# Softmax probabilities transposed by DMA within SBUF, and the feed-forward stage begun inside the last attention slot

## The chip, the cores and the metric

The kernel runs on the 8 cores of one Trainium2 chip. The batch of 32 sequences is split four to a core; the cores exchange nothing. The metric is device time in microseconds (us) of the slowest core. TensorE (PE) multiplies matrices, VectorE (DVE) and ScalarE (ACT) do elementwise work and move results out of PSUM, GpSimd (POOL) does small column arithmetic and issues accumulating loads, SyncE (SP) only issues DMAs. Each engine works through its own list of instructions in order and waits on semaphores that others raise.

## The reference

For a sequence x (2048 tokens, 1024 features), with one attention head:

```
w = softmax(causal(x Wq (x Wk)^T / 32));  a = layernorm(x + w (x Wv))
h = bit_linear(a, w1)          # 4096 hidden; a quantized per token to 8 bit, w1 to -1/0/1
h = silu(depthwise_conv1d(h, 3 taps along the tokens) + conv_b)
y = layernorm(a + bit_linear(h, w2))
```

The ternary weights are scaled by the mean magnitude of w1 and w2, the tokens by their own largest magnitude.

## The kernel before

**Attention.** After a head that builds M = Wq Wk^T, `T` = 64 slots run per core (`NTT`), 16 (`NT`) for each of the four sequences; slot t handles 128 queries, and i = t mod 16 is its place in the sequence. PE does in slot t: `scores(t)` (L582) into PSUM banks 0 to 3; the "fillers" of `slot_order` (L58), that is transposes of the probabilities of the slot before (`T`), two halves of V for this slot and two units of Q for the next 512 tokens, all through a ring of two PSUM banks (6 and 7) that ACT empties (`ring_out`, L979); then `values(t-1)` (L612), which multiplies the transposed probabilities PT by V. In the first slot of a sequence V comes behind `values`. In the last four slots there is no Q left. DVE does in slot t `softmax(t)` (mask, row maximum), `token_quant(t-2)`, a ternary piece of weight in part of the slots, then `attention_out(t-1)` (evicts banks 4 and 5 and takes the statistics of the norm). POOL turns these into a scale (`normal`), ACT applies it (`x_norm`, L991). ACT computes exp into Pb (L1064).

**The transposes.** `p_transposes(t, g)` (L599) turns up to eight 128 x 128 blocks of Pb by matmuls with an identity into a ring bank, and ACT copies the bank to PT (L986). A slot has i+1 blocks, one group for i < 8 and two above: 544 blocks and 96 groups in all. Group 0 of slot t-1 is done right behind `scores(t)`, group 1 right ahead of `values(t-1)`.

**SP** issues per slot: the load of x for the residual (L323), pieces of weight to be made ternary and the store of finished ones (`load_piece`, L301, which waits for the piece two before it), and the store of the quantized tokens of slot t-2 (`store_xq`, L314, which waits for DVE). In slots 24 to 31 two pieces are handled, and the load of the second waits for ACT's magnitudes (L958), the last work of ACT in the slot.

**Feed-forward.** 16 units of 512 tokens, 16 steps each, one pair of hidden blocks a step. PE does `F1` of step n (L672) and, 24 steps later, `F2` (L693). `F1` results pass DVE (`pair_out`, L829; two `taps` passes, L877; `maxima`, L897) and ACT (first tap, silu, magnitude). For each pair of the first unit a product with token 0 alone (L664) is scaled by `first_token` on DVE (L820) into the carry that POOL's `fill` (L430) puts ahead of the convolution's window.

**The turn from the one to the other.** After slot 63 comes a last pass (t = 64) with the transposes of slot 63 and `values(63)`. Only then SP waits for everything, stores a row of zeros, loads the tokens of units 0 and 1 by transposing DMAs from DRAM (`load_xq`, L341; XQ), token 0 likewise, and then w1 (`load_w1`, L336). `F1` of step 0 needs all three. DVE's loop has `attention_out(63)` and `unit_scales(0)` ahead of it, and `token_quant(63)` in step 0.

Of the kernel before, what the change touches and what calls it, by code (L numbers as in the profile page):

```python
# [13 lines left out]
OP = mybir.AluOpType  # L14
# [106 lines left out]
def build_program():  # L121
# [15 lines left out]
    d_idb = dram("identb", [128, 128], BF16, "ExternalInput")  # L137
# [18 lines left out]
    identB = SB("identB", 128, BF16)  # L156
# [5 lines left out]
    onlyb = SB("onlyb", 4, F32)  # L162

# [36 lines left out]
    assert oL + 32768 <= nc.sbuf_top, (oL + 32768, nc.sbuf_top)  # L200
# [27 lines left out]
    xq0 = at("xq0", [128, ND * 16], BF16, oE + 14400)  # L228
# [7 lines left out]
    def bank(b, n=1):  # L236
# [4 lines left out]
        "vCast aCast vInit vS vL vU vE vT vM vF vQ vSx vC0 vTern vMean "  # L241
        "aHead aRing aS aN aTap aSilu aSx aSq aMax aYe aY1 aY2 aY aAbs "
        "gInit gFill gSave gN gM gY").split()
    S = {n: es.enter_context(nc.semaphore(n)) for n in stage_sems}
    NSLOT = {"c": 5, "wq": 4, "wk": 4, "wv": 1, "xt": 8, "xr": 2, "x2o": 2, "xqo": 2, "xqz": 1, "xq0": 1, "xqi": 2,
             "pl": 2, "pst": 2, "w1": 8, "w2": 8, "ob": 4, "yo": 4}
# [3 lines left out]
    def slot(kind, n):  # L250

        k = NSLOT[kind]
        return DS[kind][n % k], 16 * (n // k + 1)

# [23 lines left out]
    with es, nc.Block() as block:  # L278

        @block.sync  # L280
        def _(e):
# [10 lines left out]
            for n, (dst, src) in enumerate(((identB, d_idb), (identF, d_idf), (maskf, d_mask),  # L292
                                            (convw, d_cw), (convb, d_cb))):
                e.dma_start(dst[:, :], src).then_inc(DS["c"][n], 16)
# [23 lines left out]

            next_piece = 0
            for t in range(NTT):  # L320
                if t >= 2:
                    w.wait_ge(S["vL"], 5 * (t - 2) + 2)
                e.dma_start(xres[t % 2][:, :], d_x[t * 128:(t + 1) * 128, :]  # L323
                            ).then_inc(slot("xr", t)[0], 16)
                if t == 0:
                    w.wait_ge(*slot("xt", 1))
                    load_piece(0)
                for _u in slot_pieces(t):
                    next_piece += 1
                    load_piece(next_piece)  # L330
                if t >= 2:
                    store_xq(t - 2)
            load_piece(len(PIECES) + 1)
            store_xq(NTT - 2)

            def load_w1(P):  # L336
                if P >= 8:
                    w.wait_ge(S["pF1"], P - 7)
                e.dma_start(w1r[P % 8][:, :], d_w1q[P % NP]).then_inc(slot("w1", P)[0], 16)

            def load_xq(u):  # L341

                if u == LASTU:
                    w.wait_ge(DS["xqz"][0], 16)
                for t in range(4 * u + 3, min(4 * u + 5, NTT)):
                    w.wait_ge(*slot("xqo", t))
                if u >= 2:
                    w.wait_ge(S["pF1"], NP * (u - 1))
                e.dma_start_transpose(XQ[u % 2][:, :].rearrange("p (c t) -> p c t", t=512),  # L349
                                      d_xq[512 * u + 1:512 * u + 513, :]  # L350
                                      ).then_inc(slot("xqi", u)[0], 16)

            def load_w2(n):

                if n >= 8:
# [3 lines left out]

            w.wait_ge(S["pA"], 3 * NT)  # L360
            w.wait_ge(*slot("pst", 14))
            w.wait_ge(*slot("pst", 15))
            e.dma_start(d_xq[NTT * 128:NTT * 128 + 1, :].rearrange("o (p k) -> (o p) k", k=8),
                        carry[:, 0:4].bitcast(BF16)).then_inc(DS["xqz"][0], 16)
            load_xq(0)
            w.wait_ge(S["vTern"], 96)
            e.dma_start_transpose(xq0[:, :].rearrange("p (c t) -> p c t", t=16), d_xq[0:16, :]
                                  ).then_inc(DS["xq0"][0], 16)
            load_xq(1)
            for n in range(7):  # L370
                load_w1(n)
            for n in range(STEPS):
                if n + 7 < NPAIR:
                    load_w1(n + 7)
                if n == 1:
                    store_xq(NTT - 1)
# [21 lines left out]
        def _(e):  # L398
            w = Waits(e)
            e.memset(carry[:, :], 0.0).then_inc(S["gInit"], 1)  # L400
            ov = onlyb[:, :].rearrange("p (c k) -> p c k", k=2)
# [15 lines left out]
            w.wait_ge(S["gInit"], 4)  # L417
# [12 lines left out]
            def fill(P):  # L430
# [7 lines left out]
                if P < NP:  # L438
                    w.wait_ge(S["vC0"], P + 1)
# [72 lines left out]
        def _(e):  # L512
# [53 lines left out]
            w.wait_ge(DS["c"][1], 16)  # L566

            def fillers(units):
                for u in units:
                    if u[0] == "T":  # L570
                        p_transposes(*u[1:])
                        continue
# [26 lines left out]
            def p_transposes(t, g):  # L599
                i = t % NT  # L600
                r = RA[("T", t, g)]
                w.wait_ge(S["aS"], t + 1)
                if r >= 2:
                    w.wait_ge(S["aRing"], r - 1)
                b = bank(6 + r % 2).bitcast(BF16)
                for c in range(min(8, i + 1 - 8 * g)):
                    k = 8 * g + c
                    mm = e.transpose(b[:, c * 128:(c + 1) * 128],  # L608
                                     Pb[t % 2][:, k * 128:(k + 1) * 128], identB[:, :])
                mm.then_inc(S["pRing"], 1)  # L610

            def values(t):  # L612
                i = t % NT
                w.wait_ge(*evicted(("T", t, 0)))
# [4 lines left out]
                for c in range(i + 1):  # L619
                    if c == 8:  # L620
                        w.wait_ge(*evicted(("T", t, 1)))
# [6 lines left out]
            for t in range(NTT + 1):  # L628
# [5 lines left out]
                fillers(before)  # L634
                if t >= 1:
                    values(t - 1)
                fillers(behind)

            for what, k in steps_b():
                if what in ("F1", "sx", "Tm", "bc"):  # L640
# [12 lines left out]
                elif what == "F1":  # L653
# [3 lines left out]
                    if u == 0:  # L657
# [3 lines left out]
                        w.wait_ge(S["vC0"], k - 1)  # L661
# [55 lines left out]
        def _(e):  # L717
# [13 lines left out]
            for n in range(2, 5):  # L731
                w.wait_ge(DS["c"][n], 16)
# [86 lines left out]

            def first_token(P):  # L820

                w.wait_ge(S["pC0"], P + 1)
                w.wait_ge(S["aSx"], 1)
                w.wait_ge(S["gInit"], 4)
                e.tensor_scalar(carry[:, :].rearrange("p (c k) -> p c k", k=2)
                                [:, 2 * P:2 * P + 2, 1], bank(6 + P % 2)[:, 0:2], sx0, None,
                                OP.mult).then_inc(S["vC0"], 1)
# [84 lines left out]
            for t in range(NTT + 1):  # L912
# [6 lines left out]
                for kind, m in slot_pieces(t):  # L919
                    if kind == "Q":  # L920
                        ternary(m)
                if t >= 1:
# [4 lines left out]
            w.wait_ge(S["gInit"], 1)  # L927
            w.wait_ge(S["vMean"], 8)
            unit_scales(0)
            for n in range(STEPS):  # L930
# [20 lines left out]
        def _(e):  # L951
# [27 lines left out]
            def ring_out(u):  # L979

                src = ring_bank(u)
                if u[0] == "T":
                    _T, t, g = u
                    cnt = min(8, t % NT + 1 - 8 * g)
                    w.wait_ge(S["pA"], t - 1)
                    e.copy(PT[t % 2][:, 1024 * g:1024 * g + 128 * cnt],  # L986
                           src.bitcast(BF16)[:, 0:128 * cnt]).then_inc(S["aRing"], 1)
                else:
                    project(u, src, "aRing")
# [61 lines left out]
            for t in range(NTT + 1):  # L1051
                before, behind = slot_order(t)
                units = before + behind
                early = 2
# [16 lines left out]
                for kind, m in slot_pieces(t):  # L1071
                    if kind == "A":
                        magnitudes(m)
            w.wait_ge(DS["c"][3], 16)
            w.wait_ge(DS["c"][4], 16)
            x_norm(NTT - 1)

            def token_scales(u):
# [3 lines left out]
                if u == 0:  # L1082
                    e.copy(sx0, bank(2 * half)[:, 0:1])
# [8 lines left out]

            token_scales(0)
            for n in range(STEPS + 2):
                if n < NPAIR:
# [11 lines left out]
                if n == 0:  # L1107
                    x_store(NTT - 1)
# [48 lines left out]
def _consts():  # L1157
    identb = np.eye(128, dtype=ml_dtypes.bfloat16)
# [3 lines left out]
    return identb, identf, maskf  # L1162
# [39 lines left out]
```

## Time and profile before

| | |
|---|---|
| time, three runs | 3421.32, 2891.37, 3220.61 us; median 3220.61 |
| the profiled execution | 2892.56 us, its span 2891.0 us |
| PE / DVE / ACT / POOL busy | 97% / 79% / 58% / 18% of the span |
| chain that ended last | PE 88%, DVE 5%, issue 3% |
| granted TensorE clock, by core | 0.988 to 0.990 |

Busy shares are means over stages with different limits. The head takes until about 68 us, attention until 1004 us, the feed-forward stage the rest. Times of rows count from the span's start; the profile is that of the slowest core (core 2).

### The profile page before, as it was taken

The page shows a single profiled execution, that of the slowest core. Times are in us where ns is not written, and L with a number is a line of the kernel's source. Part 1 is how long each engine was busy: PE and PEld are TensorE (multiplying, and loading weights), DVE is VectorE, ACT ScalarE, POOL GpSimd, SP SyncE. Part 2 cuts the span into 40 slices and gives each one's busy share as a digit, 9 for nine tenths or more (in the row PEclk, how much of TensorE's full clock was granted, in tenths as well). Part 3 has the DMA queues.
Part 4 walks back from the last instruction along what each step waited for, and adds up shares of the span by engine and source line. Part 5 has one row for each costly group of instructions (what it writes and reads, how often), then busy time and mean ns, then how long its engine had stood idle before and what let it go on. Part 6 is the DMA issues. An engine that isn't in the chain of part 4 may idle for free.

```text
span 2891.0 us, 45902 instructions; the slowest of 8 cores (2886.0 to 2891.0 us)
## 1 busy us (share of the span) xinstructions
PE 2794.0 (97%) x13745; PEld 1303.5 (45%) x13745; DVE 2276.2 (79%) x2913; ACT 1666.2 (58%) x2331; POOL 533.3 (18%) x1049
## 2 busy tenths in 40 slices
PE   7999999999999977999999999999999999999997
PEld 2444444444444433444444444444444444444443
DVE  0554666686687779998988989989989989989880
ACT  3554554433343356566666667666766666666653
POOL 0100100010000001122222223222223222222221
PEclk9999999999999988999999999999999999999999
DMA  9854667565454343366466565556556555655546
GB/s 211 246 181 140 214 212 222 171 217 171 127 186 171 124 111 88 106 167 172 139 175 172 142 166 164 155 155 174 157 156 156 160 168 148 169 169 145 146 140 181
DMA packets 256788, 475.14 MB, mean 164 GB/s; under 512 B 86160, under 2 KB 102800, under 8 KB 248224
## 3 DMA queue, kind: packets, MB, share of 16 engines
q1 hardware_dynamic: 212112, 352.65, 39.3%
q0 software_dynamic: 26000, 52.43, 11.5%
q10 hardware_dynamic: 18432, 67.12, 6.0%
q8 instruction: 114, 1.87, 0.3%
q14 instruction: 130, 1.06, 0.1%
HBM read 381.91 MB, written 92.28 MB: 164 GB/s over the span
## 4 chain that ended last, share of the span: by engine, by line
PE 88%; DVE 5%; issue 3%; DMA 1%; ACT 1%; SPq 1%; POOL 0%; DVEq 0%; ACTq 0%; POOLq 0%
PE ps L693 29%; PE ps L672 27%; PE ps L592 8%; PE ps L623 8%; PE ps L529 7%; PE ps L520 7%; DVE H L892 2%; DVE hs L839 1%; PE ps L608 1%; DMA wst<-wk 1%; DVE HQ L872 1%; PE ps L536 1%; SPq L349 0%; PE ps L705 0%; DVE small L801 0%
## 5 line engine op out<-in xcount | busy, mean ns | idle before, releaser
L672 PE MATMUL ps<-XQ,w1r 128*128 128x512 bf16 x4096 | 936.0, 382 | 8.3 <-DVE hs L839 8.1
L693 PE MATMUL ps<-w2r,HQ 128*128 128x512 fp8e4 x4096 | 923.9, 379 | 3.8 <-ACT ob L1013 3.5
L892 DVE SCALAR_TENSOR_TENSOR H<-hs,convw,H 128x512 f32<-128x512 f32 (+1 forms) x1024 | 699.0, 744 | 0.9 <-ACT H L1104 0.3
L672 PEld LDWEIGHTS ps<-XQ,w1r 128*128 128x128 fp8e4 x4096 | 401.8, 98 | 494.0 <-issue 25.5
L693 PEld LDWEIGHTS ps<-w2r,HQ 128*128 128x128 bf16 x4096 | 401.0, 98 | 482.6 <-issue 7.7
L1127 ACT ACTIVATE H<-H,convb 128x512 f32<-128x512 f32 x512 | 340.4, 712 | 341.9 <-DVE H L892 341.5
L839 DVE TENSOR_TENSOR hs<-ps,sxb 128x1024 f32<-128x1024 f32 x256 | 311.9, 1218 | 114.7 <-PE ps L672 112.0
L1104 ACT ACTIVATE H<-hs,convw 128x512 f32<-128x512 f32 x512 | 338.8, 709 | 66.7 <-DVE hs L839 31.2
L445 POOL COPY hs<-carry 128x4 f32<-128x4 f32 x192 | 171.3, 892 | 957.8 <-DVE H L892 957.8
L905 DVE TENSOR_TENSOR macc<-macc,abuf 128x1024 f32<-128x1024 f32 x240 | 292.1, 1217 | 4.9 <-ACT abuf L1137 4.8
L872 DVE TENSOR_TENSOR HQ<-H,sqb 128x2048 int16<-128x2048 f32 x128 | 291.9, 2280 | 2.9 <-ACT sqb L1091 2.8
L986 ACT COPY PT<-ps 128x1024 bf16<-128x1024 bf16 (+4 forms) x96 | 73.3, 764 | 359.9 <-PE ps L608 359.9
L1137 ACT ACTIVATE abuf<-H 128x1024 f32<-128x1024 f32 x240 | 253.7, 1057 | 34.6 <-ACT H L1127 0.6
L592 PE MATMUL ps<-XT,QT 128*128 128x512 bf16 (+3 forms) x1280 | 245.8, 347 | 0.8 <-ACT QT L972 0.8
L623 PE MATMUL ps<-V,PT 128*128 128x512 bf16 x1088 | 245.3, 379 | 1.1 <-DVE x2b L787 1.1
L529 PE MATMUL ps<-XT,M 128*128 128x512 bf16 x1024 | 232.2, 379 | 4.1 <-ACT V L972 2.7
L520 PE MATMUL ps<-Wv,XT 128*128 128x512 bf16 x1024 | 231.8, 379 | 0.3 <-ACT PT L986 0.2
L592 PEld LDWEIGHTS ps<-XT,QT 128*128 128x128 bf16 x1280 | 120.6, 98 | 122.1 <-issue 1.3
L421 POOL TENSOR_SCALAR small<-small 128x1 f32<-128x1 f32 x64 | 14.5, 227 | 869.0 <-DVE small L794 869.0
L801 DVE TENSOR_REDUCE small<-x2b 128x1 f32<-128x1024 f32 x64 | 78.1, 1220 | 115.2 <-ACT x2b L995 115.2
L787 DVE SCALAR_TENSOR_TENSOR x2b<-ps,small,xres 128x1024 f32<-128x1024 f32 x64 | 82.2, 1284 | 104.8 <-PE ps L623 104.0
L623 PEld LDWEIGHTS ps<-V,PT 128*128 128x128 bf16 x1088 | 105.1, 98 | 122.5 <-issue 2.0
(89 smaller groups left out, 2116.9 us busy)
## 6 DMA issues: line engine op xcount, KB each, us to landing
w2r<-w2q_s SPq DMA_DIRECT2D x512, 256.0 KB, 3.1
w1r<-w1q_s SPq DMA_DIRECT2D x256, 256.0 KB, 2.7
xres<-x SPq DMA_DIRECT2D x64, 512.0 KB, 4.3
stage<-w1t SPq DMA_DIRECT2D x32, 1024.0 KB, 7.1
x_s<-x2b ACTq DMA_DIRECT2D x64, 512.0 KB, 3.8
stage<-w2t SPq DMA_DIRECT2D x32, 1024.0 KB, 6.5
ob<-x_s POOLq DMA_DIRECT2D x64, 512.0 KB, 7.9
y<-ob ACTq DMA_DIRECT2D x64, 512.0 KB, 3.6
```

The costliest lines, as they stand in the source:

```text
L520: mm = e.matmul(bank(b), XT[s % 2][:, cd * T + i * 128:cd * T + (i + 1) * 128], Wv[:, cd * D + h * 512:cd * D + (h + 1) * 512], start=(cd ...
L529: mm = e.matmul(bank(b), M[:, cd * D + ce * 128:cd * D + (ce + 1) * 128], XT[s % 2][:, cd * T + sb * 512:cd * T + (sb + 1) * 512], start=( ...
L592: mm = e.matmul(ps[:, kb * 512:kb * 512 + n], QT[t // 4 % 2][:, ce * 512 + iq * 128:ce * 512 + (iq + 1) * 128], XT[s % 2][:, ce * T + kb * ...
L623: mm = e.matmul(bank(4 + h), PT[t % 2][:, c * 128:(c + 1) * 128], V[:, c * D + h * 512:c * D + (h + 1) * 512], start=(c == 0), stop=(c == i))
L672: mm = e.matmul(bank(2 * half + c), w1r[k % 8][:, cd * 256 + c * 128:cd * 256 + (c + 1) * 128], XQ[u % 2][:, cd * 512:(cd + 1) * 512], sta ...
L693: mm = e.matmul(bank(4 + 2 * q + h), HQ[:, c * 512 + tok:c * 512 + tok + 128], wc[:, h * 512:(h + 1) * 512], start=(c == 0), stop=(c == NH ...
L839: e.tensor_tensor(hv[:, :, 2:514], bank(2 * half, 2).rearrange("p (c k) -> p c k", k=512), sxb[u % 2][:, :].unsqueeze(1).to_broadcast([128 ...
L872: e.tensor_tensor(hi.rearrange("p (c k) -> p c k", k=512), h4, sqb[:, :].unsqueeze(1).to_broadcast([128, 4, 512]), OP.mult).then_inc(S["vQ ...
L892: e.scalar_tensor_tensor(o[:, 0:m], hv[:, c * 514 + k:c * 514 + k + m], convw[:, 3 * ch + k:3 * ch + k + 1], o[:, 0:m], OP.mult, OP.add).t ...
L905: e.tensor_tensor(macc[:, :], macc[:, :], abuf[P % 2][:, :], OP.max).then_inc(S["vM"], 1)
L1104: e.activation(hslot(q), hv[:, c * 514:c * 514 + 512], AF.Copy, scale=convw[:, 3 * ch:3 * ch + 1]).then_inc(S["aTap"], 1)
L1127: e.activation(o, o, AF.Silu, bias=convb[:, ch:ch + 1]).then_inc(S["aSilu"], 1)
```

## The change

The matmul transposes, their ring units and the identity are removed. SP issues in their place, for each slot, one or two transposing DMAs from Pb to PT (both in SBUF), in the queue ahead of `store_xq`, after a wait for exp of that slot. `values(t)` waits for their landing in two halves; exp of slot t waits for those of slot t-2. In slots 50, 51 and 52 SP issues `load_xq(0)`, token 0 with `load_xq(1)`, and the first seven loads of w1. `values(63)` moves behind `F1` of step 0; on DVE `unit_scales(0)` moves to slot 63, `attention_out(63)` and `token_quant(63)` into steps 0 and 1; on ACT `x_norm(63)` and `x_store(63)` into steps 0 and 1. `first_token` moves from DVE to ACT, one step ahead. The row of zeros comes from a small tile of its own.

```diff
 def slot_order(t):
-    first = [("T", t - 1, g) for g in range(groups((t - 1) % NT))] if 1 <= t <= NTT else []
     v = [("V", t, h) for h in range(2)] if t < NTT else []
     q = [("Q", t // 4 + 1, 2 * (t % 4) + k) for k in range(2)] if t // 4 + 1 < NTT // 4 else []
-    fill = q if t % NT == 0 and t else v + q
-    before = first[0:1] + fill + first[1:2]
-    return before, (v if t % NT == 0 and t else [])
+    if t % NT == 0 and t:
+        return q, v
+    return v + q, []
...
+            def transpose_p(t):
+                i = t % NT
+                w.wait_ge(S["aS"], t + 1)
+                if t >= 2:
+                    w.wait_ge(S["pA"], t - 1)
+                for g in range(groups(i)):
+                    n = min(8, i + 1 - 8 * g)
+                    e.dma_start_transpose(
+                        PT[t % 2][:, 1024 * g:1024 * g + 128 * n].rearrange("p (c k) -> p c k", k=128),
+                        Pb[t % 2][:, 1024 * g:1024 * g + 128 * n]
+                    ).then_inc(DS[f"pt{g}"][t % 2], 16)
...
                 for _u in slot_pieces(t):
                     next_piece += 1
                     load_piece(next_piece)
+                transpose_p(t)
                 if t >= 2:
                     store_xq(t - 2)
+                if t == 3 * NT + 2:
+                    load_xq(0)
+                elif t == 3 * NT + 3:
+                    e.dma_start_transpose(xq0[:, :].rearrange("p (c t) -> p c t", t=16),
+                                          d_xq[0:16, :]).then_inc(DS["xq0"][0], 16)
+                    load_xq(1)
+                elif t == 3 * NT + 4:
+                    for n in range(7):
+                        load_w1(n)
...
             def values(t):
-                w.wait_ge(*evicted(("T", t, 0)))
+                w.wait_ge(*transposed(t, 0))
...
             for what, k in steps_b():
+                if what == "F1" and k == 1:
+                    values(NTT - 1)
...
             for n in range(STEPS):                      # DVE
-                if n < NP:
-                    first_token(n)
                 if n < NPAIR:
                     pair_out(n)
                 if n == 0:
+                    attention_out(NTT - 1)
+                if n == 1:
                     token_quant(NTT - 1)
...
                     L = 128 * (t % NT + 1)              # ACT, exp
                     w.wait_ge(S["vS"], 3 * t + 3)
+                    if t >= 2:
+                        w.wait_ge(*transposed(t - 2, 0))
+                        if groups((t - 2) % NT) > 1:
+                            w.wait_ge(*transposed(t - 2, 1))
...
             token_scales(0)
+            first_token(0)
             for n in range(STEPS + 2):
+                if n + 1 < NP:
+                    first_token(n + 1)
```

## Rows read from the trace of the kernel before

**Rows 1.** Busy time by stretch: PE, PEld, DVE, ACT, POOL; granted clock, DMA share, GB/s.
```profile
760.00:1004.00 244.00, 241.45 (x1282) 116.89 (x1281) 178.88 (x281) 94.85 (x139) 17.99 (x51) 1.00 0.43 153
1004.00:1040.00 36.00, 16.07 (x104) 7.58 (x103) 11.63 (x21) 4.44 (x7) 1.61 (x6) 0.67 0.68 162
1040.00:1100.00 60.00, 47.32 (x380) 22.81 (x379) 59.91 (x86) 45.57 (x63) 3.98 (x24) 0.97 0.18 54
```

**Rows 2.** Groups of instructions by line: the transposes on PE.
```profile
L608 PE MATMUL ps<-identB,Pb 128*128 128x128 bf16 x544 | 45.9, 219 | 0.0
```

**Rows 3.** PE in order of time, end of attention: start, duration, line; [idle before <-releaser].
```profile
984.41 0.61 PE L608 MATMUL ps<-identB,Pb 128*128 128x128 bf16 x8
984.86 3.63 PE L520 MATMUL ps<-Wv,XT 128*128 128x512 bf16 x16
...
988.72 6.64 PE L623 MATMUL ps<-V,PT 128*128 128x512 bf16 x30
...
997.31 7.07 PE L623 MATMUL ps<-V,PT 128*128 128x512 bf16 x32 [1.07 <-DVE x2b L787]
1008.49 1.30 PE L649 MATMUL ps<-identF,small 128*128 128x128 f32 x5 [4.11 <-DVE small L817]
1025.61 0.56 PE L664 MATMUL ps<-xq,w1r 128*128 128x1 bf16 x16 [15.81 <-DMA w1r<-w1q_s]
...
1036.55 3.61 PE L672 MATMUL ps<-XQ,w1r 128*128 128x512 bf16 x16
```

**Rows 4.** DVE in order of time, end of attention and first steps.
```profile
998.59 0.21 DVE L794 BATCH_NORM_AGGREGATE small<-st12a 128x2 f32<-128x12 f32 x1
...
1033.70 1.21 DVE L801 TENSOR_REDUCE small<-x2b 128x1 f32<-128x1024 f32 x1
...
1036.30 0.69 DVE L809 TENSOR_SCALAR xq<-ytmp 128x1024 bf16<-128x1024 f32 x1
...
1038.17 2.73 DVE L892 SCALAR_TENSOR_TENSOR H<-hs,convw,H 128x512 f32<-128x512 f32 x4
...
1050.05 0.21 DVE L825 TENSOR_SCALAR carry<-ps,small 128x2 f32<-128x2 f32 x1
1050.18 1.21 DVE L839 TENSOR_TENSOR hs<-ps,sxb 128x1024 f32<-128x1024 f32 x1
```

**Rows 5.** POOL and ACT in order of time: norm scale, norm, first tap.
```profile
1000.13 0.26 POOL L427 TENSOR_SCALAR small<-small 128x1 f32<-128x1 f32 x1 [0.18 <-POOL small L424]
...
1000.49 1.24 ACT L995 ACTIVATE x2b<-x2b,small 128x1024 f32<-128x1024 f32 x1 [2.62 <-POOL small L427]
...
1038.41 1.34 ACT L1104 ACTIVATE H<-hs,convw 128x512 f32<-128x512 f32 x2 [3.15 <-DVE hs L839]
```

**Rows 6.** Transposing DMAs and weight pieces: SP's issue (ns in the second), landing.
```profile
1014.02 1.21 SPq L367 DMA_TRANSPOSE xq<-xq_s  x1
...
L349 SPq DMA_TRANSPOSE XQ<-xq_s x16: 3990/6428/7675, 1006.3 to 2570.0; - x16
...
DMA to landing us min/median/max: 6.1/9.2/10.4
...
xq<-xq_s SPq DMA_TRANSPOSE x1, 2.7
...
stage<-w2t SPq DMA_DIRECT2D x32, 1024.0 KB, 6.5
```

**Rows 7.** In order of time, slots 15 and 31: end of exp, issues, values.
```profile
289.61 0.20 ACT L1064 ACTIVATION_READ_ACCUMULATOR Pb<-ps,small 128x1 f32 x1
...
302.12 7.07 PE L623 MATMUL ps<-V,PT 128*128 128x512 bf16 x32
...
515.11 15.59 SPq L311 DMA_DIRECT2D stage<-w1t  x2
...
538.42 7.07 PE L623 MATMUL ps<-V,PT 128*128 128x512 bf16 x32
```

**Rows 8.** PE in order of time, slot 53 (i = 5).
```profile
834.40 1.89 PE L529 MATMUL ps<-XT,M 128*128 128x512 bf16 x8 [0.79 <-ACT V L972]
```

More of the change, by code:

```diff
@@ L162, in build_program @@
     onlyb = SB("onlyb", 4, F32)
+    zrow = SB("zrow", 8, BF16)
     psums = SB("psums", 32, F32)
@@ L253, in slot, with transposed @@
         return DS[kind][n % k], 16 * (n // k + 1)
+    def transposed(t, g):
+        n = sum(1 for k in range(t % 2, t + 1, 2) if groups(k % NT) > g)
+        return DS[f"pt{g}"][t % 2], 16 * n
     RA = ring_a()
@@ L291, in _ @@
                             ).then_inc(slot("wk", n)[0], 16)
-            for n, (dst, src) in enumerate(((identB, d_idb), (identF, d_idf), (maskf, d_mask),
+            for n, (dst, src) in enumerate(((identF, d_idf), (maskf, d_mask),
                                             (convw, d_cw), (convb, d_cb))):
@@ L317, in store_xq, with load_w1, load_xq @@
                             ).then_inc(slot("xqo", t)[0], 16)
+            def load_w1(P):
+                if P < 8:
+                    w.wait_ge(S["pA"], 3 * NT)
+                    w.wait_ge(*slot("pst", P // 2 * 2))
+                    w.wait_ge(*slot("pst", P // 2 * 2 + 1))
+                else:
+                    w.wait_ge(S["pF1"], P - 7)
+                e.dma_start(w1r[P % 8][:, :], d_w1q[P % NP]).then_inc(slot("w1", P)[0], 16)
+            def load_xq(u):
+                if u == LASTU:
+                    w.wait_ge(DS["xqz"][0], 16)
+                for t in range(4 * u + 3, min(4 * u + 5, NTT)):
+                    w.wait_ge(*slot("xqo", t))
+                if u >= 2:
+                    w.wait_ge(S["pF1"], NP * (u - 1))
+                else:
+                    w.wait_ge(S["pA"], 3 * NT)
+                e.dma_start_transpose(XQ[u % 2][:, :].rearrange("p (c t) -> p c t", t=512),
+                                      d_xq[512 * u + 1:512 * u + 513, :]
+                                      ).then_inc(slot("xqi", u)[0], 16)
+            def transpose_p(t):
[9 more added lines that the diff above has]
+                    ).then_inc(DS[f"pt{g}"][t % 2], 16)
             next_piece = 0
@@ L330, in _ @@
                     load_piece(next_piece)
+                transpose_p(t)
                 if t >= 2:
                     store_xq(t - 2)
+                if t == 3 * NT + 2:
[7 more added lines that the diff above has]
+                        load_w1(n)
             load_piece(len(PIECES) + 1)
             store_xq(NTT - 2)
[L336 to L351, printed above, removed]
+            w.wait_ge(S["gInit"], 2)
+            e.dma_start(d_xq[NTT * 128:NTT * 128 + 1, :].rearrange("o (p k) -> (o p) k", k=8),
+                        zrow[:, :]).then_inc(DS["xqz"][0], 16)
             def load_w2(n):
@@ L357, in load_w2 @@
                 e.dma_start(w2r[n % 8][:, :], d_w2q[n % NP]).then_inc(slot("w2", n)[0], 16)
[L360 to L371, printed above, removed]
             for n in range(STEPS):
@@ L374, in _ @@
                     load_w1(n + 7)
-                if n == 1:
+                if n == 4:
                     store_xq(NTT - 1)
@@ L416, in _ @@
             e.memset(nhalf[:, :], -0.5).then_inc(S["gInit"], 1)
[L417 removed]
+            w.wait_ge(S["gInit"], 5)
             def normal(sem, v, par):
@@ L438, in fill @@
                 if P < NP:
-                    w.wait_ge(S["vC0"], P + 1)
+                    w.wait_ge(S["aC0"], P + 1)
                 w.wait_ge(S["gSave"], P - NP + 1)
@@ L597, in scores @@
                 mm.then_inc(S["pS"], 1)
[L599 to L610, printed above, removed]
             def values(t):
                 i = t % NT
-                w.wait_ge(*evicted(("T", t, 0)))
+                w.wait_ge(*transposed(t, 0))
                 w.wait_ge(*evicted(("V", t, 1)))
@@ L634, in _ @@
                 fillers(before)
+                if t == NTT:
+                    break
                 if t >= 1:
@@ L730, in _ @@
                               ).then_inc(S["vCast"], 1)
-            for n in range(2, 5):
+            for n in range(1, 4):
                 w.wait_ge(DS["c"][n], 16)
@@ L818, in unit_scales @@
                                 OP.mult, OP.mult).then_inc(S["vSx"], 1)
[L820 to L827, printed above, removed]
             def pair_out(P):
@@ L921, in _ @@
                         ternary(m)
+                if t == NTT:
+                    break
                 if t >= 1:
@@ L925, in _ @@
                     mean_sum(t // NT - 1)
-            w.wait_ge(S["gInit"], 1)
-            w.wait_ge(S["vMean"], 8)
-            unit_scales(0)
+                if t == NTT - 1:
+                    unit_scales(0)
             for n in range(STEPS):
@@ L979, in ring_out @@
             def ring_out(u):
[L981 to L989, printed above, removed]
+                project(u, ring_bank(u), "aRing")
             def x_norm(t):
@@ L1053, in _ @@
                 units = before + behind
-                early = 2
+                early = 1
                 for u in units[0:early]:
@@ L1073, in _ @@
                         magnitudes(m)
+            w.wait_ge(DS["c"][2], 16)
             w.wait_ge(DS["c"][3], 16)
-            w.wait_ge(DS["c"][4], 16)
-            x_norm(NTT - 1)
             def token_scales(u):
@@ L1082, in token_scales @@
                 if u == 0:
-                    e.copy(sx0, bank(2 * half)[:, 0:1])
+                    w.wait_ge(S["vTern"], 96)
+                    e.copy(sx0, bank(2 * half)[:, 0:1]).then_inc(S["aSx0"], 1)
                 m = 511 if u == LASTU else 512
@@ L1091, in hidden_scales, with first_token @@
                 e.copy(sqb[:, :], bank(2 * half)).then_inc(S["aSq"], 1)
+            def first_token(P):
+                w.wait_ge(S["pC0"], P + 1)
+                w.wait_ge(S["aSx0"], 1)
+                w.wait_ge(S["gInit"], 5)
+                e.activation(carry[:, :].rearrange("p (c k) -> p c k", k=2)
+                             [:, 2 * P:2 * P + 2, 1], bank(6 + P % 2)[:, 0:2], AF.Copy, scale=sx0
+                             ).then_inc(S["aC0"], 1)
             token_scales(0)
+            first_token(0)
             for n in range(STEPS + 2):
+                if n + 1 < NP:
+                    first_token(n + 1)
                 if n < NPAIR:
@@ L1107, in _ @@
                 if n == 0:
+                    x_norm(NTT - 1)
+                if n == 1:
                     x_store(NTT - 1)
@@ L1185 @@
         np.asarray(L0_ffn_conv_b, dtype=np.float32).reshape(NH, 128).T)
-    identb, identf, maskf = _consts()
+    identf, maskf = _consts()
     nc = _get_program()
```

29 lines of the change are left out of this document (11 added, 18 removed).

## The prediction

> **What bounds the kernel now.** I read the busy shares by stretch first, then the order of time on PE and DVE where the stretches change. In attention PE is busy 241.45 of 244 us at full granted clock, DVE 178.88 [rows 1]: here the end moves by what PE no longer does. At the turn PE works 16.07 of 36 us and DVE 11.63, at a mean granted clock of 0.67: both wait. From 1040 us DVE is busy 59.91 of 60 and PE 47.32: the first steps hang on DVE, until F2 joins and PE is full again. So three accounts: PE time up to the end of the last scores, waiting from there to DVE's first full step, DVE time in the first 16 steps. What they give moves the rest of the kernel, which the change leaves alone.
>
> **Sum against which run.** Durations are those of the profiled execution, 2892.56 us. The median of the three runs, 3220.61, is 11% above it, the lowest, 2891.37, beside it; the forecast is for runs like the profiled one.
>
> **1. Matmul transposes removed.** Eight take from 984.41 to 984.86, 0.45 us or 0.056 us each [rows 3]. The group's 45.9 us [rows 2] counts the pipeline's overlap; the path is 544 x 0.056 = 30.6. I count 513 here (31 belong to slots 62 and 63, part 3): 28.9 us. Not all of it is path: in slots 52 to 54 and 36 to 38 PE waits up to 0.79 us for an eviction of V, which stands behind a norm that DVE is late with [rows 8]. The 36 blocks of these six slots give nothing: 2.0 back. Left: **26.9 us**. ACT's copies to PT go too; ACT does not bound attention (94.85 of 244 [rows 1]).
>
> **2. Transposing DMAs added.** 96 issues on SP. No row shows a transpose from SBUF to SBUF. The nearest are those from DRAM: 512 x 1024 values take 6.43 us to issue and 9.2 to land, 16 x 1024 take 1.21 and 2.7 [rows 6]. On the straight line between, 128 x 1024 is 1.21 + 5.22 x 112/496 = 2.4 us of issue and 4.2 to landing; both halves of slot i = 15 have landed 6.6 us after exp. Below: size costs nothing, 1.2 and 2.7 a half. Above: sixteen rows at a time, one strip behind the other, 8 x 1.21 = 9.7 us a half. I take the line, as the 32-fold transfer took only five times the strip's issue; the ends make the range and a rival.
>
> Time there is: exp of slot 15 ends at 289.81, `values(15)` starts at 302.12 [rows 7], which 1.3 us of vanishing transposes brings nearer: 11.0 against 6.6. Other slots have two more filler units or another V behind theirs, and hide it better. Slot 31 is the exception. SP issues its second weight piece only after ACT's magnitudes, until 530.70, and the transposes now queue behind it; `values(31)` comes at 538.42 - 1.3 [rows 7]. That leaves 6.4 us, for 6.5 of landing of the piece [rows 6] and 4.2 of the first half, if the queue is served in order: 4.3 late; if not, nothing. I take **4 us lost**. Slots 24 to 30 pass the same queue with 4 us or more to spare over slot 31.
>
> Behind the new wait for exp on SP stand `store_xq`, the next residual load and weight pieces. SP stood there anyway, waiting for DVE's quantization that follows exp; 4.8 us of issue in the longest slots then delay transfers that are due a slot later. If this cover goes, the residual load is late next and holds `attention_out`. The moved loads (two of 6.4 us of issue, one of 1.2, seven of w1) fall into slots 50 to 52: a transpose queued behind one of them is late by its landing, 9.2 us [rows 6], and by its own 3 or so, against a room that I put at slot 15's 11.0 or more, since both filler pairs lie behind these slots. Counted as nothing; without that room, a few us once or twice. ACT's wait for landings two slots back is met before `values` of that slot; if late, evictions behind it stop PE's ring. The added 17.8 MB (544 blocks of 32 KB), at the 6.4 us that 1 MB took to issue, are 114 us over the 900 of attention, beside a DMA share of 0.43 [rows 1]: room.
>
> **3. The turn.** Let S be the end of `scores(63)`, 984.41. Before, DVE's first taps start at 1038.17 [rows 4]: S + 53.8. In it PE waits 15.81 us for w1 alone, behind XQ in SP's queue [rows 3]. After the change these loads are long there, and: V of slot 63 and `values(62)` end at S + 3.5 + 6.6 = S + 10.1. DVE's `attention_out(62)` ended 998.80, 3.4 us behind `values(62)` [rows 3, 4]; with `unit_scales` S + 13.7. Scale transposes (1.30 at the low clock; half of that otherwise) until S + 14.8; token 0 and F1 of step 0, 0.56 + 3.45 [rows 3], S + 18.8; `values(63)`, 6.9, S + 25.7; `attention_out(63)`, 3.4, S + 29.1. POOL's norm scale comes 1.6 us behind it (1000.39 after 998.80 [rows 4, 5]), and POOL's `fill(0)` stands behind that: S + 31. ACT's first taps, 1.34, and `x_norm(63)`, 1.24 [rows 5], S + 33.4; `token_quant(63)`, 1033.70 to 1036.99 or 3.3 [rows 4], S + 36.7; then DVE's taps. 53.8 - 36.7 = **17.1 us**. The new wait is this one: step 0's taps behind `values(63)` and its norm. Nothing else of the first steps is shorter than in the run before.
>
> **4. `first_token` off DVE.** It starts 0.13 us before the next instruction [rows 4]; 14 full steps: **1.8 us**. ACT has 45.57 of 60 us in this stretch [rows 1] and takes it.
>
> Sum: 26.9 - 4 + 17.1 + 1.8 = 41.8; 2892.6 - 41.8 = **2851 us**, 1.4% less.
>
> **A rule against it.** Rows 6 put 32 blocks of 128 x 128 into 9.2 us, 0.29 us a block. The Trainium skill, page "VectorE: DVE Perf Modes", section "The three transpose paths", has 1309 ns for a block by DMA against 390 on TensorE; by it, as an estimate, the sum would be some 2944 us. The trace disagrees for DRAM sources and is silent for SBUF.
>
> **Rivals.**
> *Strips in series.* Place: the landing that `values` waits for. Price: the upper bound, 1.21 us a block of 128 x 128. A slot then needs 1.21(i+1) + 1.5 us after exp: 20.9 at i = 15. Late by 9.9 in slots 15 and 47, 14.5 in slot 31, about 9 in slot 63 (room of 12 by part 3), about 16 over slots 24 to 30 with the piece ahead, about 18 over slots 59 to 62, which have no Q (in slot 62 some 13 of room: 3.5 of V, 6.2 of `values`, 6.9 of scores, 3.5 of V, less about 6.7 from scores to the end of exp): 77 us, 73 more than counted, 2924. Each 0.1 us on a block is about 20 us over these 202 blocks: slower than before from 1.06 us a block, by 2% from 1.34. For it: the strip's row, and that no SBUF source is in the trace. Against: a transfer of 32 such strips was issued in 4.0 to 7.7 us [rows 6], 0.24 us a strip and not 1.21. Chance 0.18, of it 0.1 over 2950.
> *The turn gives nothing back*, because something in my chain of twelve handovers is late (POOL's or ACT's order): 2851 + 17 = 2868. Against: each link has a row. 0.09.
> *DVE becomes the bound of attention*, so that the transposes were never path: 2851 + 27 = 2878. For: the six slots of rows 8. Against: 178.88 of 244. 0.05.
> *More comes back*: half-clock steps of F1 in the DVE-bound stretch (it shows 0.97 [rows 1]) vanish, no queue delay in slot 31, PE's wait at the turn shorter: 2830. For: the clock fell after PE's idle at the turn, which shrinks from about 21 to 4 us. 0.12.
> *Forecast* as worked out, 2838 to 2862: 0.56.
>
> **Numbers.** Range: from 2828 (the last rival) to 2905, which takes in the two middle ones, their mixtures and the lower part of the serial one; about 0.04 lies below, 0.15 above. Two per cent, about what a measurement of this kernel can tell from no change, is 58 us: below 2835 only the larger part of the last rival and a corner of the forecast, 0.13; above 2950 the upper part of the serial one and what I have not seen, 0.12; between, 0.75.
>
> **What would show it.** After: no L608 rows; PE over 99% busy in attention with no wait on PT; transposes landing in 3 to 5 us; a wait of some 4 us ahead of `values(31)` alone; scores of slot 63 ending about 31 us earlier less 2 and 4; about 37 us from there to the first taps, against 53.8; a DVE step shorter by 0.13 us. Wrong if PT's landings grow with size by more than 1 us a block (waits ahead of `values` at i = 15), if SP runs late with residual loads (DVE waiting for xres), or if the first steps stall on ACT.

## The result

The changed kernel takes 2851.2 us (lowest run 2850.69); the ratio to the kernel before is **0.9858, 95% interval 0.9843 to 0.9873**. The sum had given 2851. (Some runs of either kernel, up to 3421 us, went with a lower clock on a die; ratios leave them out, and a time below is the median of all runs, or the lowest run where half of them went so.)

**Where it came from.** I cut each core's profile at four events: first scores, end of `scores(63)` (taken as the start of PE's next instruction), DVE's first taps, first F2. Medians of the eight cores, in us:

| stage | before | after | difference | forecast |
|---|---|---|---|---|
| head | 65.7 | 66.9 | +1.2 | 0 |
| attention to the end of `scores(63)` | 915.5 | 890.3 | -25.2 | -22.9 |
| from there to the first taps | 53.2 | 38.1 | -15.1 | -17.1 |
| to the first F2 | 120.3 | 117.5 | -2.8 | -1.8 |
| rest | 1732.5 | 1732.8 | +0.3 | 0 |
| slowest core's span | 2891.0 | 2849.9 | -41.1 | -41.8 |

Every core of the kernel before spent 915.5 to 915.6 us in attention; after the change they spread from 889.1 to 893.0. (Medians of stages need not add up to the slowest core.)

### The profile page after: what moved, and what is told of

Its sections match the earlier page's. It is cut to its first block, busy times and chain, and to the rows that moved or that the text cites. A ratio compares the mean times of both kernels' runs of the same rounds, so it can differ in the third digit from the quotient of the medians.

```text
span 2849.9 us, 44671 instructions; the slowest of 8 cores (2844.4 to 2849.9 us)
## 1 busy us (share of the span) xinstructions
PE 2750.4 (97%) x12969; PEld 1273.2 (45%) x13201; DVE 2273.8 (80%) x2897; ACT 1599.9 (56%) x2251; POOL 542.2 (19%) x1050
## 4 chain that ended last, share of the span: by engine, by line
PE 85%; DVE 6%; issue 4%; DMA 1%; ACT 1%; POOL 1%; DVEq 0%; SPq 0%; POOLq 0%; ACTq 0%
PE ps L703 29%; PE ps L682 27%; PE ps L629 8%; PE ps L611 7%; PE ps L552 6%; PE ps L543 6%; DVE H L893 2%; DVE hs L840 1%; DMA wst<-wk 1%; DVE HQ L873 1%; PE ps L559 1%; DVE x2b L797 1%; ACT x2b L989 0%; DVE small L811 0%; PE ps L659 0%
## 5 line engine op out<-in xcount | busy, mean ns | idle before, releaser
L682 PE MATMUL ps<-XQ,w1r 128*128 128x512 bf16 x3955 | 911.5, 382 | 15.7 <-DVE hs L840 8.0
L974 ACT CAST V<-ps 128x512 bf16<-128x512 f32 x128 | 74.6, 583 | 448.9 <-PE ps L543 448.6
```

The source lines that it names most:

```text
L682: mm = e.matmul(bank(2 * half + c), w1r[k % 8][:, cd * 256 + c * 128:cd * 256 + (c + 1) * 128], XQ[u % 2][:, cd * 512:(cd + 1) * 512], sta ...
```

## The profile after

Busy time by stretch, columns as in [rows 1]: attention's last quarter, the turn, two stretches of first steps.

```profile
740.00:970.00 230.00, 225.43 (x1073) 105.17 (x1093) 175.21 (x272) 73.95 (x111) 17.01 (x48) 1.00 0.67 198
970.00:1000.00 30.00, 25.82 (x162) 12.63 (x165) 15.86 (x27) 6.15 (x11) 2.62 (x9) 0.89 0.31 89
1000.00:1040.00 40.00, 32.65 (x251) 15.70 (x256) 39.66 (x50) 32.27 (x51) 7.88 (x18) 0.96 0.21 60
```

The turn keeps PE at work (25.82 of 30 us, against 16.07 of 36 in [rows 1]) and the clock at 0.89 in place of 0.67. DVE still sets the pace behind it (39.66 of 40). The DMA share in attention rose from 0.43 to 0.67. In the first stretch PE is busy 98.0%, where I had over 99%; 1073 matmul records beside 1093 weight loads say that some are missing.

PE's waits of attention and of the turn, out of the list for the whole execution: line waited at, releaser; total, times, longest.

```profile
PE ps L552 <- ACT V L974: 5.3, 8, 1.3
PE ps L659 <- DVE small L827: 4.1, 1, 4.1
PE ps L629 <- DVE small L790: 1.1, 1, 1.1
PE ps L629 <- DMA PT<-Pb: 0.8, 1, 0.8
```

The list shows one `values` waiting for PT, 0.8 us, and it is that of slot 31, as foretold; I had priced it at 4. The wait of 1.1 us that it puts down to DVE is one for PT too, at `values(34)`: L790 is there the first instruction of `attention_out(34)`, which itself waits for `values(34)`. In both slots PE starts 0.24 us after the landing. SP and PE in slots 31 and 34, with the landings of their transposes:

```profile
501.99 12.73 SPq L312 DMA_DIRECT2D stage<-w1t  x2
514.87 5.21 SPq L353 DMA_TRANSPOSE PT<-Pb  x2
DMA to landing us min/median/max: 7.4/7.6/7.8
522.93 7.07 PE L629 MATMUL ps<-V,PT 128*128 128x512 bf16 x31 [0.82 <-DMA PT<-Pb]
...
549.05 2.04 SPq L353 DMA_TRANSPOSE PT<-Pb  x1
DMA to landing us min/median/max: 11.6/11.6/11.6
560.92 1.46 PE L629 MATMUL ps<-V,PT 128*128 128x512 bf16 x6 [1.05 <-DVE small L790]
```

The other cores: at slot 31 six wait 0.9 to 1.7 us and core 6 not at all; some add waits of 0.2 to 1.2 us in slots 2, 3, 18 and 19. These waits make most of the spread: 889.1 us, the attention of core 6, plus the waits of a core gives its own attention to within 0.3 us, but for core 5 (1.4 more).

The transposing DMAs in the group of the tile PT (issue in ns, then landing, minimum/median/maximum), and two single answers for one slot each: slot 15, and slot 38 (i = 6), whose DMA was issued at 596.42, 3 us behind a 1 MB load of x that POOL issued.

```profile
L353 SPq DMA_TRANSPOSE PT<-Pb x96: 1130/1287/4520, 73.2 to 966.7; - x96
DMA to landing us min/median/max: 2.3/4.5/12.1
...
DMA to landing us min/median/max: 3.2/3.2/3.2
...
DMA to landing us min/median/max: 12.1/12.1/12.1
```

```profile
593.63 0.96 POOL L429 DMA_DIRECT2D XT<-xt  x1
```

My straight line gave 2.4 us of issue and 4.2 to landing for eight blocks. The issue is half of that (median of the groups with eight, 1.25). The median of all landings, 4.5, looks like the line, but hides two kinds: 2.3 us for one block and 3.2 for eight where nothing else is in the queues, 8 to 12 beside a bulk load. Size matters little here; company does. Slot 15, which I took for the tight one, had 11.0 us of room for 3.2.

PE and DVE in order of time at the turn, answering [rows 3, 4]:

```profile
962.47 6.64 PE L629 MATMUL ps<-V,PT 128*128 128x512 bf16 x29
973.19 1.30 PE L659 MATMUL ps<-identF,small 128*128 128x128 f32 x5 [4.08 <-DVE small L827]
974.28 0.61 PE L674 MATMUL ps<-xq,w1r 128*128 128x1 bf16 x16
974.75 5.96 PE L682 MATMUL ps<-XQ,w1r 128*128 128x512 bf16 x16
980.55 7.07 PE L629 MATMUL ps<-V,PT 128*128 128x512 bf16 x31
```

```profile
987.87 1.28 DVE L797 SCALAR_TENSOR_TENSOR x2b<-ps,small,xres 128x1024 f32<-128x1024 f32 x1 [5.68 <-PE ps L629]
...
995.27 1.22 DVE L811 TENSOR_REDUCE small<-x2b 128x1 f32<-128x1024 f32 x1 [2.46 <-ACT x2b L989]
...
998.50 2.73 DVE L893 SCALAR_TENSOR_TENSOR H<-hs,convw,H 128x512 f32<-128x512 f32 x4
```

The wait for w1 (15.81 us in [rows 3]) is gone. What is late next is the chain I had written down, link by link: with S = 959.01 on this core, F1 of step 0 starts at S + 15.7 (15.4 forecast), but takes 5.96 us and not 3.6: PE had idled 4.08 us, and its granted clock over 973 to 980.6 is 0.57. From there the chain keeps my distances and ends at S + 39.5 instead of 36.7. This core is one of the two worst; on all eight, F1 of step 0 takes 4.6 to 6.0 us after the same wait, and the turn 38.0 to 39.5. The trace of before had the row (the last one here); I had taken the price from a later step, at 1036.55 [rows 3].

```profile
973.00:980.60 7.60, 7.41 (x38) 3.74 (x39) 3.18 (x7) 2.05 (x4) 1.06 (x3) 0.57 0.22 84
```

```profile
1026.03 6.42 PE L672 MATMUL ps<-XQ,w1r 128*128 128x512 bf16 x16
```

## The experiments

The cuts of code are shortened; `...` and comments stand for what is left out.

**The two halves apart.** e1 is the kernel before with `transpose_p` in SP's loop and without the matmul transposes; e2 is the changed kernel with the matmul transposes, their evictions and the identity put back.

```diff
 # e1, against the kernel before: the change's slot_order, transposed(), transpose_p(),
 # ring_out(), the waits of values() and exp; nothing else
+                transpose_p(t)
 # e2, against the changed kernel
-                transpose_p(t)
+                    if u[0] == "T":
+                        p_transposes(*u[1:])
```

> The kernel before with the transposing DMAs within SBUF alone; the turn to the feed-forward stage as it was. Theory (the terms add): attention ends 24.5 us earlier, as in the changed kernel, and the 31 transposes of the last two slots give 1.9 more, so about 2866 us, ratio 0.991. Rival (the gain in attention is given back at an unchanged turn, because SP's loads there still wait for the end): 2885 us or more, ratio 0.998 and up.

> The changed kernel with the matmul transposes, their evictions and their ring units put back; early loads, moved last values and first_token on ACT kept. Theory (the terms add): from the end of the last scores to DVE's first taps about 40 us against 53.8, and 1.4 us from first_token, so about 2877 us, ratio 0.995. Rival (the early loads need the queue that the removed ring units left, or ACT is too full with first_token and PT's copies): less than 8 us gained, ratio above 0.997.

e1: 2867.6 us, ratio 0.9913 (0.9896 to 0.9929). e2: 2876.1 us, 0.9941 (0.9925 to 0.9958). Against 2893.1 of the same chip that is 25.5 and 17.1 us; by the ratios 0.87% and 0.59%, together 1.46%, and the whole change gives 1.42%, each to some 0.15%. The terms add, and both rivals fall. In e2 attention takes 915.5 to 915.8 us on all cores again, so the spread between cores came with the DMAs; its turn takes 37.8 us, like the change's.

e2 also parts the low clock from the wait ahead of it. There PE waits 2.79 us for the scales on every core. On cores 0, 2, 4 and 6 the granted clock stays 1.00, F1 of step 0 takes the 3.61 us of full clock, and the turn 37.0 us; on the other four it is 0.78 over the next 7.6 us, F1 takes 4.5 to 5.3, and the turn 38.5 to 38.7. Cores 2 and 1:

```profile
996.00:1003.60 7.60, 7.07 (x50) 3.76 (x51) 4.38 (x10) 2.05 (x4) 1.06 (x3) 1.00 0.19 71
996.53 0.73 PE L662 MATMUL ps<-identF,small 128*128 128x128 f32 x5 [2.79 <-DVE small L830]
997.50 3.61 PE L685 MATMUL ps<-XQ,w1r 128*128 128x512 bf16 x16
...
996.00:1003.60 7.60, 6.63 (x40) 3.24 (x41) 4.14 (x10) 2.06 (x4) 1.06 (x3) 0.78 0.18 71
996.97 0.73 PE L662 MATMUL ps<-identF,small 128*128 128x128 f32 x5 [2.79 <-DVE small L830]
997.95 5.26 PE L685 MATMUL ps<-XQ,w1r 128*128 128x512 bf16 x16
```

**Order in SP's queue.** e3 issues the second weight piece of slots 24 to 31 behind the transposes.

```diff
-                for _u in slot_pieces(t):
+                todo = [u for u in slot_pieces(t)]
+                for _u in todo[0:1]:
                     next_piece += 1
                     load_piece(next_piece)
                 transpose_p(t)
+                for _u in todo[1:]:
+                    next_piece += 1
+                    load_piece(next_piece)
```

> The changed kernel with SP's second weight piece of slots 24 to 31 issued behind the slot's transposing DMAs instead of ahead of them. Theory: the wait of values(31) on PT (0.8 us) goes, and the landings of slots 24 to 31, now up to 12 us, fall to 3 to 5 us; in time 0 to 2 us, ratio to before 0.985 to 0.986. Rival (the queue order costs the 4 us that were forecast, hidden in other waits): 4 us or more gained, ratio 0.9845 or less.

2851.2 us, ratio 0.9855 (0.9839 to 0.9872): no change. The wait at slot 31 is gone on all eight cores, its landing is 3.2 us on the slowest (7.8 before the edit), and slots 33 and on come 1.0 us earlier than in the change by the medians. The time does not show it: the slowest core, now core 5, still waits 1.07 us for PT at `values(34)`, where the landing takes 11.7. So the queue's order was real and worth 1 us, not 4. That landings in all of slots 24 to 31 would fall to 3 to 5 us did not come true: three of the eight (7.8 to 12.0 us) still stand above it.

**The chain at the turn.** e4 lets DVE do `unit_scales(0)` in slot 48.

```diff
-                if t == NTT - 1:
+                if t == 3 * NT:
                     unit_scales(0)
```

> The changed kernel with unit_scales(0) done by DVE in slot 48 instead of at the end of slot 63. Theory (the turn's chain hangs on PE's wait for the scales and on F1 of step 0 at the low clock behind it): PE's wait of 4.1 us goes, F1 of step 0 takes 3.6 us instead of 6.0, values(63) and all behind it come 6.4 us earlier: about 2845 us, ratio to before 0.9836. Rival (DVE's token_quant(62) and the norm behind it hold the chain): under 2 us gained, ratio 0.985 or more.

2847.5 us, ratio 0.9844 (0.9829 to 0.9858). The rows (PE, then DVE, of its slowest core) show what was expected:

```profile
973.05 0.71 PE L659 MATMUL ps<-identF,small 128*128 128x128 f32 x5
973.60 0.54 PE L674 MATMUL ps<-xq,w1r 128*128 128x1 bf16 x16
974.00 3.61 PE L682 MATMUL ps<-XQ,w1r 128*128 128x512 bf16 x16
...
995.41 2.73 DVE L893 SCALAR_TENSOR_TENSOR H<-hs,convw,H 128x512 f32<-128x512 f32 x4
```

PE no longer waits, the granted clock over the same stretch is 1.00, F1 of step 0 takes 3.61 us, and from the end of scores to the first taps it is 32.3 us on every core, 5.8 less than the median of the change. The median span falls by 4.5, from 2846.2 to 2841.7, the time by 3.7: the slowest core spent 896.3 us in attention that time (in slot 28 DVE waits 7.9 us for a weight piece, and PE behind it). e4 takes away the wait and the low clock together; with e2, where the same kind of wait costs F1 nothing on the cores whose clock stays up, the low clock is shown as the cause of the 1 to 3 us by which the turn ended behind S + 36.7.

```profile
973.00:980.60 7.60, 7.55 (x52) 3.96 (x52) 4.31 (x7) 1.24 (x1) 1.06 (x3) 1.00 0.24 80
```

**The price of an instruction.** e5 transposes each 128 x 128 block with a DMA of its own.

```diff
-                    e.dma_start_transpose(PT[..., 1024 * g:1024 * g + 128 * n], Pb[...])
+                    for c in range(8 * g, 8 * g + n):
+                        e.dma_start_transpose(PT[..., 128 * c:128 * c + 128], Pb[...])
```

> The changed kernel with each 128 x 128 block of the probabilities transposed by a DMA of its own: 544 issues instead of 96. Theory (the price sits in the instruction: issue 1.13 us at least, whether one block or eight): slot i = 15 needs 16 x 1.13 = 18 us of issue and some 20 to landing, against a room of 11 to 12 us at the ends of sequences; late as in the rival with strips in series, 50 to 80 us in all, 2900 to 2930 us. Rival (the price sits in the bytes: an issue of one block is an eighth of that of eight): 2850 to 2860 us.

The lowest run takes 2972.7 us, the profile's span is 2971.2: slower than both ranges. SP's issues of slots 59 and 63, and PE's waits:

```profile
1000.89 15.90 SPq L354 DMA_TRANSPOSE PT<-Pb  x12
...
1081.63 20.92 SPq L354 DMA_TRANSPOSE PT<-Pb  x16
```

```profile
PE ps L630 <- DMA PT<-Pb: 68.4, 26, 6.1
PE ps L553 <- ACT V L975: 25.2, 12, 5.2
```

Sixteen blocks hold SP for 20.92 us, 1.31 each, while eight in one instruction take 1.25 (the median above). The price is the instruction's, as the theory had it. The loss is larger than it said, as it counted late landings alone: SP issues without a break and sets the length of the long slots. The Trainium skill, page "VectorE: DVE Perf Modes", section "The three transpose paths", states 1309 ns for a 128 x 128 block by DMA: the trace agrees where an instruction moves one block (1.31 us), and does not where it moves eight (0.16 us a block). This run is also the serial rival of the prediction played out: 1.31 us a block, 102 us lost in attention and 12 at the turn (medians 992.8 and 49.7), where I had 73 in all. The slots that I had named lose most: 14 to 15 us each behind slots 15, 31 and 47.

**Room.** e8 issues each transposing DMA again after the first has landed; `values` waits for the second.

```diff
+                for g in range(groups(i)):
+                    sem, v = transposed(t, g)          # now 32 a slot
+                    w.wait_ge(sem, v - 16)
+                    e.dma_start_transpose(PT[...], Pb[...]).then_inc(sem, 16)
```

> The changed kernel with every transposing DMA issued a second time after the first has landed; values waits for the second. The time from exp to the transposed block grows from some 5 to 7 us to 10 to 14. Theory (a room of 10 to 20 us hides the landing): only the ends of sequences are late, 2 us in slots 15 and 47, 7 in slot 31, a few where landings are slow: 2855 to 2870 us. Rival (the transposes are near the edge everywhere, and the spread between cores is their landing): 30 us or more, 2880 us and up.

The lowest run takes 2924.0 us; attention 959.1 (median), 69 more than the change. The theory's size falls, and its place too: slots 8 to 18 and 40 to 52 lose nothing, `values` of slots 15 and 47 among them, where I had expected some of it (`values(31)` does cost 8.8 on the slowest core); slots 2 to 7, 19 to 32, 35 to 39 and 53 to 56 lose it, among them those behind loads of x, with two weight pieces and those just behind the moved loads of XQ and w1. PE's waits and SP's from 80 to 1000 us (slowest core):

```profile
PE ps L637 <- DMA PT<-Pb: 40.9, 15, 8.7
PE ps L560 <- ACT V L982: 12.7, 10, 4.0
PE ps L637 <- DVE small L812: 7.9, 1, 7.9
```

```profile
SPq L48 <- DMA PT<-Pb: 271.3, 62, 14.1
SPq L48 <- ACT Pb L1070: 161.5, 35, 10.1
```

The third line is again a wait for PT, that of `values(31)`: 48.8 us of the 74 that this core loses to core 0 of the change are PE waiting for PT itself. The rival (30 us or more) has the size right, not "everywhere". e9 then asks whether the loads of x make it: each 1 MB load is cut into quarters, one a slot; e10 and e11 do the same to e6 (below) and to the change.

```diff
-                if i % 4 == 1 and s + 1 < NSEQ:
+                if s + 1 < NSEQ:
...
-                    load_xt(s + 1, i // 4)
+                    load_quarter(s + 1, i // 4, i % 4)     # two of the eight row groups
```

> e8 (every transposing DMA twice, the second after the first has landed) with each 1 MB load of x for the next sequence cut into four of 256 KB, one a slot, where it was one load in every fourth slot. Theory (what makes a transpose land late is a bulk transfer beside it, so it is late in the slots of those loads, with i of 1 to 7, and not at i = 15): the 69 us that e8 lost in attention fall to 15 to 35, some 2865 to 2885 us. Rival (the second landing is simply too much for the room, whatever else is in the queues): 55 us or more lost in attention, 2905 us and up.

> The changed kernel with the loads of x for the next sequence cut into quarters, one a slot; the turn as in the change. Theory: attention 887 to 889 us on all cores instead of 889.1 to 893.0, 2847 to 2849 us. Rival: 2851 us, unchanged.

e9: lowest run 2916.8 us, attention 952.1 by the median: 7 of 69 us came back. The theory that the loads of x are the cause falls; what e8 loses is mostly elsewhere. A landing awaited by SP also delays the pieces, residual loads and transposes behind it (271 us of such waiting in SP), and I cannot part the two with these runs: a second transpose that SP does not wait for was not run. e11: lowest run 2850.6, ratio 0.9859 (0.983 to 0.9887), attention 889.4 to 893.1: unchanged. Seven of its cores still wait 0.6 to 1.0 us for PT at slot 31, where the weight piece is ahead in SP's queue, and three lose 1.2 to 2.2 in slot 26.

**first_token.** e7 puts it back on DVE.

```diff
             for n in range(STEPS):                      # DVE
+                if n < NP:
+                    first_token(n)
```

> The changed kernel with first_token back on DVE, one small instruction in each of the first 16 steps. Theory (DVE sets the pace of these steps, each pays 0.13 us): first steps 1.8 to 2.8 us longer, 2853 to 2854 us. Rival (the shorter first steps come from other things, as the state of the clock): 2851 us.

2851.4 us, ratio 0.9858 (0.9843 to 0.9874): the rival. DVE's step is 4.92 us in the change (two starts of `pair_out` in a row, 1015.29 and 1020.21) against 5.04, but the medians from the first taps to F2 are 117.5 and 118.2: the stages do not part by more than their spread. Step by step they do: steps 3 to 12 of DVE take 49.3 us on all eight cores of the change and 50.6 on all of e7 and of before, so 1.3 of my 1.8 us are there. From step 13 on, where DVE waits for F1, the rest of the stage goes from 60.8 to 63.3 us over the cores of the change and from 60.4 to 63.9 in e7, and the time shows nothing. In before that rest took 1.5 us more (62.8 against 61.3, medians); this gain came with the turn (63.3 in e1, 61.1 in e2), and by what is open.

**A better turn.** e6 takes e3 and e4 and changes the orders that hold the first taps.

```diff
             # POOL: ahead of the norm of slot 63
+                if t == NTT:
+                    fill(0)
             # ACT: scales and first token ahead of x_norm(62); first_token(1) behind the taps
+                if t == NTT:
+                    token_scales(0)
+                    first_token(0)
             # DVE
                 if n == 0:
+                    token_quant(NTT - 2)
+                    taps(0)
                     attention_out(NTT - 1)
```

> The changed kernel with three orders changed at the turn: unit_scales(0) in slot 48; on ACT token_scales(0) and first_token(0) ahead of x_norm(62) and first_token(1) behind the taps of step 0; on POOL fill(0) ahead of the norm of slot 63; on DVE token_quant(62) and the taps of step 0 behind pair_out(0) and ahead of attention_out(63). SP's second weight pieces behind the transposes as in e3. Theory (the chain over values(63), its norm and POOL's order holds the first taps): 7 us of e4 at the turn and 3 us more, less what the slowest core's attention gives away: 2842 us, ratio 0.982. Rival (what the turn gives is taken back by F1 at the low clock in the first steps): 2847 us or more, as e4.

> e6 (reordered turn) with the loads of x for the next sequence cut into quarters, one a slot. Theory (the spread between cores in attention, 888.7 to 894.0 us, is late transposes beside these loads): attention 887 to 889 us on all cores, landings of the transposes below 9 us, 2838 to 2840 us. Rival (the spread has another source, as DVE's late norms): 2841 us as e6.

e6: 2841.4 us, ratio 0.982 (0.9803 to 0.9838). From the end of scores to the first F2 148.9 us (sum of its two medians, as the first taps now come early), against 155.6 of the change and 149.8 of e4: by then nearly all of it is e4's, and the reorder gives 1. By the end of the program it gives the 3 us expected (1880.0 us from the end of scores against 1883.2 in e4, medians); where the other 2 come from no run shows. e10: 2839.9 us, 0.9819 (0.9797 to 0.9842): with the pieces behind the transposes as in e3, seven of eight cores wait for PT nowhere, and six take 889.4 us in attention, so late landings were the spread, as its theory had it. The time is e6's within the interval, though: the slowest core takes 891.9, as DVE waits 5.6 us for a weight piece in slot 26. Landings of up to 12.7 us stay, which the theory had below 9. e6 and e10 beat both kernels.

## Why the prediction came out as it did

The time was right (2851 against 2851.2), and both halves are shown apart (e1, e2). That it fits to 0.2 us is luck: attention gave 2.3 us more than the sum had, the turn 2.0 less, the first steps 1.0 more, and the head took 1.2 that no term has. **What failed is the step "Two per cent, about what a measurement of this kernel can tell from no change."** The measured ratio is 0.9858 with an interval of 0.15% to either side; the sum's 1.4% is nine times that. I put 0.75 on "within 2%" and so called a gain that the sum itself had shown to be clear no change. The chances should have been laid on the sum's sign and its error (I had 2838 to 2862 for the forecast as worked out), not on a bound of 58.

By its own steps:
- *Matmul transposes, 26.9 us.* 28.9 of path less what stays lost: the stage gained 25.2 in all, so 3.7 did not come, where I had 2.0 in the DVE-bound slots and 4 in slot 31. The six slots lost what I had said: the core in the profile keeps a lead of 14.5 us from slot 36 to 39 and of 20.9 from slot 52 to 55, and PE's waits for V rose from 2.7 to 5.3. It waited 1.9 us for PT, 0.8 in slot 31 and 1.05 in slot 34, of which the sum had only the first.
- *4 us lost at slot 31.* Mis-sized: 0.8 measured, 1.0 by e3. The queue was served as I had it, but every part was smaller: the piece landed 5.9 us after its issue (6.5 forecast) and the first transpose 2.4 us behind the piece (4.2), against a room of 7.4 us (6.4).
- *The straight line for landings.* Right in the middle (4.5 against 4.2), wrong in kind: 2.3 to 3.2 us alone and 8 to 12 in company. For what stands alone, the lower end of my range ("size costs nothing, 1.2 and 2.7 a half") was nearer. I looked for the tight place at i = 15, where size is largest; it is in the short slots beside bulk transfers (room of 10.8 to 14 us, landings up to 12.1), where slot 34 cost 1.05 us. The moved loads of slots 50 to 52, "counted as nothing", cost nothing, with landings of 8.4 and 11.1 in slots 52 and 53.
- *The turn, 17.1 us.* 15.1 by the medians; 0.6 of the 2.0 missing is that I read core 2 of before, whose 53.8 is above the median of 53.2. The one link mis-sized is F1 of step 0: 3.45 forecast, 4.6 to 6.0 at the low clock behind PE's 4 us wait, which I had priced for the transposes ahead of it (1.30) and not for F1 itself. e2 and e4 show it.
- *first_token, 1.8.* 1.3 in steps 3 to 12, nothing in the time (e7). "Nothing else of the first steps is shorter" was wrong by 1.5 us.
- The serial rival's price was right for an instruction a block (e5) and did not apply to eight.

## What to carry to other kernels

A transposing DMA within SBUF cost nearly the same issue here for eight blocks as for one: give it many, and look for its slow landings beside bulk transfers and not where the tile is largest. Where a stage hands over to the next, look for the wait behind which the granted clock falls, price the work behind it from a row at that clock, and move the small scalar work that is waited for many slots ahead. Check the releaser that a list of waits names: one that itself waits for the waiter is not the cause. And judge a forecast against what the measurement resolves: the accounts of this sum were off by 1 to 2.3 us each, far inside the bound by which I had set the chances.

## What the runs showed of the hardware

- A transposing DMA from SBUF to SBUF: issue mostly 1.1 to 1.3 us whether it moves one block of 128 x 128 or eight (up to 4.5 beside other transfers); landing 2.3 us for one, 3.2 for eight alone, up to 12.1 beside other transfers.
- The row of 16 x 1024 from DRAM in [rows 6], 1.21 us of issue, lies beside these, and so looks like the price of an instruction and not of sixteen rows; no run varied a DRAM source.
- After 4.08 us of idle PE's granted clock over the next 7.6 us was 0.57 on the slowest core and 0.56 to 0.78 on the eight, between its levels of 1.2 and 2.4 GHz; with the wait removed it was 1.00 in the same stretch of e4. After 2.79 us of idle (e2) it was 1.00 on four cores and 0.78 on four.
